# Stage a of a two-layer network with one tap fewer on VectorE, and the bias of its first chunk taken from the products of the first rows

## What was changed

A tile more (place 1) is in `SHARED`, so that VectorE makes 44 sums a chunk and not 45; its ninth tap is a product of ScalarE and an addition of GpSimd. Two of the three products that GpSimd made for the accumulating DMAs (`SENT_BY_POOL`) are ScalarE's now. The order of additions, splits, loads and carries is another on GpSimd and on the DMA queue of SyncE. In the first chunk the bias is no longer the product of the raw weights with the shift (27 small products of TensorE): the split rows get two more columns that hold minus the mean, and their product with the scaled weights is the bias. The products of the rows have two places in PSUM in turn, and rows and centres stand at other steps.

```diff
@@ -254,9 +254,12 @@
         wq_raw = turned_place[:, 0:T * 3 * CH].rearrange("p (t o) -> p t o", t=T)
         rows = turned_place[:, T * 3 * CH:T * (3 * CH + 2 * W)].rearrange("p (t n) -> p t n", t=T)
 
-        rows_high, rows_low = x_high[:, 1, :, 0:2 * W], x_low[:, 1, :, 0:2 * W]
+        minus = early("minus", [P, T, 2])
+        WITH_SHIFT = 2 * W + 2
+        rows_high, rows_low = x_high[:, 1, :, 0:WITH_SHIFT], x_low[:, 1, :, 0:WITH_SHIFT]
+        shift_high, shift_low = rows_high[:, :, 2 * W:WITH_SHIFT], rows_low[:, :, 2 * W:WITH_SHIFT]
...
-        rows_split = early_sem("a_rows_split")
+        rows_split, shift_ready = early_sem("a_rows_split"), early_sem("a_shift")
...
 
 
@@ -316,7 +319,7 @@
...
-                nc.scalar.copy(rows_high, rows).then_inc(rows_cast, 1)
+                nc.scalar.copy(rows_high[:, :, 0:2 * W], rows).then_inc(rows_cast, 1)
...
-                nc.gpsimd.tensor_tensor(rows_low, rows, rows_high.bitcast(F32), ALU.subtract).then_inc(rows_split, 1)
+                nc.gpsimd.tensor_tensor(rows_low[:, :, 0:2 * W], rows, rows_high[:, :, 0:2 * W].bitcast(F32), ALU.subtract
+                                        ).then_inc(rows_split, 1)
+                nc.gpsimd.memset(minus[:], -1.0).then_inc(rows_split, 1)
...
@@ -350,15 +355,15 @@
...
-            SHARED, WITH_VECTOR = [2, 3, 5], 2
+            SHARED, WITH_VECTOR = [1, 2, 3, 5], 2
 
             SENT = [(1, 2), (0, 0), (0, 1), (0, 2), (1, 0), (1, 1)]
             SENT_BACK = [(1, 2)]
-            SENT_BY_POOL = [(0, 0), (0, 1), (1, 0)]
+            SENT_BY_POOL = [(0, 0)]
             LINKS = 3
             SENT_BUFFERS = 3
-            ADDED = [(0, 6), (1, 3), (0, 7), (1, 4), (2, 5), (1, 5), (1, 6), (1, 7), (0, 3), (2, 2), (0, 4), (2, 3), (0, 5)]
-            ADDED_BACK = [(0, 6), (1, 3), (0, 7), (1, 4), (2, 5), (1, 5), (1, 6), (1, 7)]
+            ADDED = [(2, 3), (0, 5), (0, 6), (0, 7), (1, 3), (1, 4), (1, 5), (2, 5), (1, 6), (1, 7), (2, 1), (0, 3), (2, 2), (0, 4)]
+            ADDED_BACK = [(2, 3), (0, 5), (0, 6), (0, 7), (1, 3), (1, 4), (1, 5), (2, 5), (1, 6), (1, 7)]
...
 
@@ -369,10 +374,10 @@
...
-            FIRST_CENTRE_AT = {1: 0, 4: 1, 8: 2, 11: 3, 14: 4, 17: 5}
-            PRODUCT_AT = {0: [(0, 7, 1)], 1: [(1, 4, 1)], 2: [(2, 5, 1)], 3: [(1, 5, 1)], 5: [(1, 6, 1)], 9: [(1, 7, 1), (0, 3, 0), (2, 2, 0)], 12: [(0, 4, 0), (2, 3, 0)], 14: [(0, 5, 0)], 17: [(0, 6, 0), (1, 3, 0)]}
-            SENT_AT = {7: [(0, 2, 0)], 15: [(1, 1, 0), (1, 2, 0)]}
-            FIRST_ROWS_AT = {0: (0,), 2: (1,), 4: (2,), 5: (3,), 6: (4, 5), 7: (6, 7), 8: (8,)}
+            FIRST_CENTRE_AT = {1: 0, 3: 1, 8: 2, 10: 3, 14: 4, 17: 5}
+            PRODUCT_AT = {0: [(0, 7, 1)], 1: [(1, 3, 1)], 2: [(1, 4, 1)], 3: [(1, 5, 1)], 4: [(2, 5, 1)], 6: [(1, 6, 1), (1, 7, 1)], 7: [(2, 1, 0)], 9: [(0, 3, 0), (2, 2, 0)], 11: [(0, 4, 0)], 12: [(2, 3, 0)], 15: [(0, 5, 0), (0, 6, 0)]}
+            SENT_AT = {9: [(0, 1, 0), (0, 2, 0)], 12: [(1, 0, 0)], 15: [(1, 1, 0)], 17: [(1, 2, 0)]}
+            FIRST_ROWS_AT = {0: (0,), 2: (1,), 3: (2,), 4: (3,), 5: (4,), 6: (5,), 7: (6,), 8: (7,), 9: (8,)}
...
 
@@ -394,8 +399,8 @@
             up = [banks[:, h, :] for h in range(2)]
             acc = [banks[:, 2 + 2 * i:4 + 2 * i, :].rearrange("p a n -> p (a n)") for i in range(2)]
             turned = banks[:, 6, :]
-            row_ps, bias_ps = turned[:, 0:2 * W], turned[:, 2 * W:2 * W + QT]
             gram_ps = banks[:, 7, 0:PAIRS * HC]
+            row_ps = [banks[:, 7, PAIRS * HC:PAIRS * HC + WITH_SHIFT], turned[:, 0:WITH_SHIFT]]
...
@@ -518,22 +523,21 @@
                         for i in range(2):
                             carry_turned(C - 1, i)
                             load_window(sp, i)
+                    if c > 0:
+                        carry_turned(c - 1, 1)
+                        carry_turned(c - 1, 0)
+                        store_lead(c - 1)
+                        carry_turned(c - 1, 2)
+                        carry_pooled(c - 1, 0)
+                        carry_turned(c - 1, 4)
                     if 0 < c and c + 1 < C:
                         load(c + 1)
                     if c > 0:
-                        carry_turned(c - 1, 2)
-                        carry_turned(c - 1, 0)
-                        store_lead(c - 1)
-                        carry_turned(c - 1, 3)
-                        carry_pooled(c - 1, 0)
-                        carry_turned(c - 1, 4)
                         store_pooled(c - 1, 0)
                         carry_pooled(c - 1, 1)
-                    if c < C:
-                        carry_turned(c, 1)
-                    if c > 0:
+                        carry_turned(c - 1, 3)
+                        store_pooled(c - 1, 1)
                         carry_turned(c - 1, 5)
-                        store_pooled(c - 1, 1)
                 for i in range(T - 1):
                     sp.wait_ge(v_stored[i], C * 16)
                 sp.wait_ge(lead_stored, (C + 1) * 16)
@@ -546,18 +550,20 @@
 
                     t = ORDER[i]
                     pe.wait_ge(w_split, i + 1)
-                    after(pe, row_kept, i)
-                    for k in range(T):
-                        nc.tensor.matmul(bias_ps[:, i:i + 1], wq_raw[:, k, columns(t)], gn0[:, 2:3],
-                                         start=(k == 0), stop=(k == T - 1))
+                    if i == 0:
+                        pe.wait_ge(gram_cleared, 1)
+                        pe.wait_ge(shift_ready, 2)
+                    after(pe, row_kept, i - 1)
                     for k in range(T):
                         for j, (w, _, xp) in enumerate(passes):
-                            last = nc.tensor.matmul(row_ps, w[:, k, columns(t)], xp[:, k, :],
+                            last = nc.tensor.matmul(row_ps[i % 2], w[:, k, columns(t)], xp[:, k, :],
                                                     start=(k == 0 and j == 0), stop=(k == T - 1 and j == 2))
                     last.then_inc(row_ready, 1)
 
                 def project(c, j):
                     t, h = ORDER[j // 2], j % 2
+                    if c == 0:
+                        pe.wait_ge(w_split, j // 2 + 1)
                     after(pe, u_written, c * STEPS + j - 1)
                     for k in range(T):
                         for i, (w, xp, _) in enumerate(passes):
@@ -580,8 +586,6 @@
                     pe.wait_ge(turned_kept, (c * KT + min(2 * p + 2, KT)) * len(PIECES) - (r1 != R))
                     if p == 0:
                         after(pe, gram_added, c)
-                    if p == 0 and c == 0:
-                        pe.wait_ge(gram_cleared, 1)
                     for r in range(r0, r1):
                         for s in range(2):
                             h = 2 * p + s
@@ -597,7 +601,7 @@
                         if c == 0:
                             for i in FIRST_ROWS_AT.get(j, ()):
                                 project_first_rows(i)
-                        if c == 0 and j == QT:
+                        if c == 0 and j == QT + 1:
                             pe.wait_ge(row_kept, QT)
                         project(c, j)
                         if j in GRAM_AT:
@@ -638,6 +642,8 @@
             @block.scalar
             def _(act):
                 act.wait_ge(weights_loaded, 32)
+                act.wait_ge(rows_split, 2)
+                nc.scalar.activation(shift_high, minus[:], ACT.Copy, scale=gn0[:, 0:1]).then_inc(shift_ready, 1)
                 for t in ORDER:
                     nc.scalar.activation(w_high[:, :, columns(t)], wq_raw[:, :, columns(t)], ACT.Copy, scale=gn0[:, 1:2]
                                          ).then_inc(w_cast, 1)
@@ -646,10 +652,10 @@
                 def keep_first_rows(i):
                     t = ORDER[i]
                     act.wait_ge(row_ready, i + 1)
-                    nc.scalar.copy(bias[:, t:t + 1], bias_ps[:, i:i + 1]).then_inc(bias_kept, 1)
+                    nc.scalar.copy(bias[:, t:t + 1], row_ps[i % 2][:, 2 * W:2 * W + 1]).then_inc(bias_kept, 1)
                     act.wait_ge(bias_kept, i + 1)
                     to = image(lead[:, 0:2 * W]) if t == LEAD else u[:, place(t), 0:2, 1:1 + W]
-                    nc.scalar.activation(to, image(row_ps), ACT.Identity, bias=bias[:, t:t + 1]).then_inc(row_kept, 1)
+                    nc.scalar.activation(to, image(row_ps[i % 2][:, 0:2 * W]), ACT.Identity, bias=bias[:, t:t + 1]).then_inc(row_kept, 1)
 
                 def evict(c, j):
                     t, h = ORDER[j // 2], j % 2
@@ -698,6 +704,8 @@
                 def sent_product(c, e, i):
                     n = sends.index((c, e, i))
                     wait_free(act, n)
+                    if i == min(n for tile, n in SENT if tile == e and (tile, n) not in SENT_BY_POOL):
+                        wait_window(c, POOLED[e])
                     tap_product(sent[:, n % SENT_BUFFERS], POOLED[e], DVE_TAPS[i]).then_inc(sent_by_scalar, 1)
 
                 def pool_product(c, e, i):
```

(41 more changed lines are left out.)

## The computation

```python
# x: (2, 384, 128, 128)
x = x + _L0_conv_ref(_gn(x), ...)      # layer 0
x = x + _L1_conv_ref(_gn(x), ...)      # layer 1
# within _L0_conv_ref
qkv = jnp.einsum('bchw,oc->bohw', x, w_qkv)
qkv = _dwconv3x3(qkv, w_dw)
q, k, v = jnp.split(qkv, 3, axis=1)
q = _l2norm(q)
k = _l2norm(k)
attn = jnp.einsum('bhcn,bhdn->bhcd', q, k) * temperature
```

## Baseline

| | us |
|---|---|
| timed runs before (2) | median 1505.4 (1492.8 and 1517.99) |
| the profiled execution, its own time | 1489.36 |
| its span on the slowest core | 1487.5 |
| VectorE busy | 1307.9 (88%) |
| TensorE busy | 1237.8 (83%) |
| GpSimd busy | 1079.0 (73%) |
| ScalarE busy | 1070.8 (72%) |
| additions of GpSimd into y in stage a (48, mean 2508 ns) | 120.4 |

### Profiler output for the unedited kernel

How to read it: one execution, slowest core, us unless ns; L and a number is a source line. 1 busy time by engine, 2 the same in 40 slices (tenths; PEclk the granted TensorE clock), 3 DMA queues, 4 the chain that set the end, 5 groups by cost and what they waited for, 6 DMA issues and landing times. The chain is left out here.

```text
span 1487.5 us, 21064 instructions; the slowest of 8 cores (1478.3 to 1487.5 us)
## 1 busy us (share of the span) xinstructions
PE 1237.8 (83%) x7551; PEld 973.7 (65%) x7551; DVE 1307.9 (88%) x1355; ACT 1070.8 (72%) x1634; POOL 1079.0 (73%) x591
## 2 busy tenths in 40 slices
PE   0039788889898899888898898886899999998996
PEld 0028566667676677676676676665677778897773
DVE  4765899999999999999999999997999996217998
ACT  1024779988889988889988889986467666458873
POOL 2001788898889899889889899877677777337874
PEclk9999999999999999999999999996999999999998
DMA  8951756655755755755755755453967773000012
GB/s 279 323 181 44 165 148 164 168 168 147 179 164 140 189 158 139 198 151 140 202 147 137 205 141 142 124 130 83 306 227 258 244 252 131 1 1 1 38 43 90
DMA packets 107643, 228.59 MB, mean 154 GB/s; under 512 B 6340, under 2 KB 59156, under 8 KB 107412
## 3 DMA queue, kind: packets, MB, share of 16 engines
q1 hardware_dynamic: 87028, 152.75, 31.0%
q0 software_dynamic: 19824, 73.93, 23.1%
q10 hardware_dynamic: 688, 0.58, 0.2%
HBM read 129.58 MB, written 31.59 MB: 108 GB/s over the span
## 5 line engine op out<-in xcount | busy, mean ns | idle before, releaser
L910 DVE SCALAR_TENSOR_TENSOR banks<-arena,taps,banks 128x1024 f32<-128x1024 f32 x624 | 767.0, 1284 | 31.4 <-ACT banks L687 23.4
L841 POOL TENSOR_TENSOR pool_y<-pool_y,product 128x1024 f32<-128x1024 f32 x160 | 404.9, 2540 | 31.3 <-DMA pool_y<-sent 21.9
L564 PE MATMUL banks<-x_high,wq_high 128*128 128x512 f32 x864 | 362.4, 419 | 0.0
L564 PE MATMUL banks<-x_high,wq_low 128*128 128x512 f32 x864 | 344.6, 399 | 0.0
L564 PE MATMUL banks<-x_low,wq_high 128*128 128x512 f32 x864 | 344.3, 399 | 0.0
L687 ACT ACTIVATE product<-arena,taps 128x1024 f32<-128x1024 f32 x208 | 234.3, 1163 | 17.7 <-POOL pool_y L841 17.0
L669 ACT ACTIVATE arena<-banks,bias 128x512 f32<-128x512 f32 (+1 forms) x256 | 176.3, 691 | 34.0 <-PE banks L564 21.1
L564 PEld LDWEIGHTS banks<-x_low,wq_high 128*128 128x128 f32 x864 | 164.6, 190 | 40.6
L564 PEld LDWEIGHTS banks<-x_high,wq_high 128*128 128x128 f32 x864 | 165.3, 191 | 34.9 <-ACT arena L669 1.1
L564 PEld LDWEIGHTS banks<-x_high,wq_low 128*128 128x128 f32 x864 | 165.6, 192 | 30.7
L575 PE MATMUL banks<-consts,y 128*128 128x128 f32 x768 | 123.1, 284 | 71.1 <-ACT qkT L727 65.1
(11 more groups left out here) (172 smaller groups left out, 2155.4 us busy)
## 6 DMA issues: line engine op xcount, KB each, us to landing
pool_y<-sent POOLq DMA_DIRECT2D x96, 512.0 KB, 4.8
a_x<-in_x SPq DMA_DIRECT2D x16, 1536.0 KB, 7.8
x<-in_x SPq DMA_DIRECT2D x16, 1536.0 KB, 10.5
x_high<-in_x POOLq DMA_DIRECT2D x15, 1536.0 KB, 9.9
v_scratch<-pool_y SPq DMA_DIRECT2D x32, 512.0 KB, 3.5
arena<-v_scratch SPq DMA_DIRECT2D x16, 1024.0 KB, 7.1
arena<-in_x SPq DMA_DIRECT2D x9, 1536.0 KB, 25.6
arena<-arena SPq DMA_DIRECT2D x88, 128.0 KB, 3.5
```

The lines of the kernel that those rows point to most:

```text
L564: last = nc.tensor.matmul(up[h], w[:, k, columns(t)], xp[:, c % 2, k, h * HALF:(h + 1) * HALF], start=(k == 0 and i == 0), stop=(k == T - ...
L841: nc.gpsimd.tensor_tensor(pool_y[:, e], pool_y[:, e], product[:, n % PRODUCTS], ALU.add).then_inc(pooled, 1)
L910: nc.vector.scalar_tensor_tensor(image(to), shifted(t, tap), taps[:, t, tap:tap + 1], image(acc[d % 2]), ALU.mult, ALU.add).then_inc(done, 1)
```

## Expected

VectorE was taken to bound stage a after the first chunk. 16 us from fewer sums plus 5 us from the first chunk made 21 us off about 1,490 us; with an upward allowance 1,473 us, 1,455 to 1,498 us in 8 of 10.

## On the chip

The edit saved 1.0% of the run time.

| | us |
|---|---|
| timed, the changed kernel (11 runs) | median 1476.75 (lowest 1474.36) |
| timed, the kernel before (10 runs, the same chips) | median 1491.51 (lowest 1486.96) |
| ratio | 0.9899, 95% interval 0.9873 to 0.9926 |
| the changed kernel's span on its slowest core | 1475.0 |

The kernel became 1.0% faster, about 15 us. The medians are over all runs, in some of which the cores of one die took some 40 us longer at a lower granted clock; the ratio is of the other runs alone.

What follows compares the result with a forecast made beforehand.

Steps and rivals of the forecast that it cites:

- an allowance of 4 us upward: Whole kernel: added to the forecast time because the two timed runs before differ by 25 us.
- That VectorE sets the pace in the chunks after the first: Middle of stage a: VectorE is the pacing engine, busy 297.19 of 300 us, with 45 sums or 57.8 us a chunk.
- GpSimd stayed level: Stage a chunks: GpSimd gains one addition of 2.51 us and loses two products of 1.31 us each.
- The price of a sum, 1.28 us: VectorE in stage a: dropping one of 45 sums a chunk saves that sum's 1.28 us, all on the path.
- In 16 chunks: Stage a: the sum saved counts in all 16 chunks, 20.5 us in total.
- A fifth off for waits, 4 us: Stage a: waits made by ScalarE's tighter, strictly ordered work take a fifth of the sums' gain, leaving 16 us.
- The first chunk, 5 us: First chunk: without nine tiles' bias products on TensorE and with an earlier second centre, VectorE gets work sooner, 5 us.
- the part given to the order: First chunk: the second centre made earlier helps VectorE get work sooner; no separate size within the 5 us.
- The way to the other side, ScalarE: Stage a: ScalarE's waits for y stay, 3.4 us comes on top; chunk 59.1 us, end about 1,511 us; no separate chance.
- Its load had been counted too high: ScalarE in stage a: load of 50.2 us a chunk becomes 53.6 us, fitting a 56.5 us chunk with under 3 us spare.

## Looking back

### Why the prediction was right on the whole, and where its steps were off

The forecast was a gain of 21 us and 1,473 us; the measured medians are 1491.51 and 1476.75 us, a ratio of 0.9899. The main cause is in stage a, 13.3 us on the mean of the cores, in two parts: one VectorE sum fewer in each chunk, and 27 small bias products fewer on TensorE in the first chunk. With the sum put back alone stage a took 6.9 us more; with the bias products put back alone it took 6.5 us more. That the forecast time lies within 4 us of the measured one is in part luck: the terms add up to 21 us, 8 us more than the traces show in stage a, and an allowance of 4 us upward for the two timed runs' scatter, no part of the mechanism, made up for half of it.

**That VectorE sets the pace in the chunks after the first.** Right. A chunk took 55.16 us on every core before, and 54.17 us with a sum fewer, and 55.16 us again with the sum put back. GpSimd stayed level, as forecast: 49.2 us busy a chunk before and 49.4 us now, worked out from 267.51 and 273.50 us in 300.

**The price of a sum, 1.28 us.** This term was mis-sized: a sum's duration was taken for its place in the order. Next to a neighbour that it doesn't depend on, a sum starts 1.19 us after the one ahead although it lasts 1.28 us; the two overlap in the trace. Three pairs of sums of the changed kernel show it, the first of two that depend on each other, the second of two that don't, the third again of two that do:

```profile
977.91 2.68 DVE L919 SCALAR_TENSOR_TENSOR banks<-arena,taps,banks 128x1024 f32<-128x1024 f32 x2
...
980.77 2.47 DVE L919 SCALAR_TENSOR_TENSOR banks<-arena,taps,banks 128x1024 f32<-128x1024 f32 x2
...
999.50 2.61 DVE L919 SCALAR_TENSOR_TENSOR banks<-arena,taps,banks 128x1024 f32<-128x1024 f32 x2
```

The length of a pair less the last one's 1.28 to 1.29 us is the distance between the starts: 1.39, 1.19 and 1.32 us. The same goes for the chunk: 45 times 1.284 are 57.8 us, and the measured chunk was 55.16 us. The Trainium skill, in "VectorE: DVE Perf Modes" under "The DRAIN you can't avoid", says: "A next op that is not held starts earlier". The trace agrees, with 1.19 us from start to start against 1.28 us of duration. And the sum that went was one that stood between two sums of one accumulator, so that without it the later waits for the one right ahead and starts 1.39 us after it. That gives back 0.19 us: 1.19 - 0.19 = 1.00 us, and 0.99 us were measured. With four more such pairs a chunk and not one sum more the chunk took 54.70 instead of 54.17 us, 0.13 us a pair. Why some pairs cost 0.13 and others 0.19 us isn't shown. The same section of the Trainium skill has eight copies at 13.88 us both with a semaphore after each and with one only after the last, and says that "the semaphore costs nothing extra here"; in this kernel the wait on the sum right ahead costs 0.13 or 0.19 us, and the measurement decides.

**In 16 chunks.** Off: only the 14 between the first and the fifteenth Gram addition gave it, 14 x 0.99 = 13.9 us. With the sum put back the start of the stage was as long (104.6 against 104.5 us); VectorE waits there anyway.

**A fifth off for waits, 4 us.** The kind was right and the size was too small. Waits of 0.7 to 2.2 us in every fourth chunk, 5.1 us in all, made up most of the 5.6 us that the 14 chunks fell short on the mean (13.9 - 8.3), and the end of the stage became 1.5 us longer. VectorE waits for the centre tap of the fourth tile, which ScalarE makes, but not for ScalarE's load as a whole: with 2 us a chunk less work for ScalarE behind this centre the 14 chunks took 764.7 us against 764.1, and with 0.9 us less ahead of it 761.1. ScalarE does 11 us of work between the third tile's centre and the fourth's there, one of the two moved products among it. At the end, ScalarE now makes three products and not two between the centre of the lead tile and the square of the last tile. VectorE's waits there, the first for that centre and the second for that square, in the changed kernel's timeline:

```profile
1007.56 1.29 DVE L959 SCALAR_TENSOR_TENSOR banks<-arena,consts,banks 128x1024 f32<-128x1024 f32 x1 [4.13 <-ACT banks L771]
...
1012.34 0.25 DVE L963 TENSOR_REDUCE rn<-squares 128x6 f32<-128x96 f32 x1 [2.17 <-ACT junk L723]
```

and in the kernel before:

```profile
1023.38 1.29 DVE L946 SCALAR_TENSOR_TENSOR banks<-arena,consts,banks 128x1024 f32<-128x1024 f32 x1 [2.66 <-ACT banks L764]
...
1026.45 0.25 DVE L950 TENSOR_REDUCE rn<-squares 128x6 f32<-128x96 f32 x1 [0.46 <-ACT junk L715]
```

Both are longer, by 1.47 and 1.71 us on this core, the slowest. Over the eight cores the first is hardly longer (2.97 against 2.75 us on the mean) and the second is 2.17 or 2.18 us on every core against 0.46 or 0.47. ScalarE's work there, in the changed kernel and then in the kernel before:

```profile
1006.32 1.13 ACT L771 ACTIVATE banks<-arena,consts 128x1024 f32<-128x1024 f32 x1
1007.38 3.22 ACT L693 ACTIVATE product<-arena,taps 128x1024 f32<-128x1024 f32 x3
1011.16 1.06 ACT L723 ACTIVATE junk<-y 128x1024 f32<-128x1024 f32 x1 [0.56 <-POOLq L860]
```

```profile
1022.14 1.13 ACT L764 ACTIVATE banks<-arena,consts 128x1024 f32<-128x1024 f32 x1
1023.20 2.18 ACT L687 ACTIVATE product<-arena,taps 128x1024 f32<-128x1024 f32 x2
1025.27 1.05 ACT L715 ACTIVATE junk<-y 128x1024 f32<-128x1024 f32 x1
```

The square starts 4.84 us after the centre and not 3.13 us: 1.71 us later, of which it waits 0.56 us for GpSimd, which adds the first of the three products into the last tile. With the sum put back alone the second wait was as long (2.17 to 2.19 us), so it comes with the rest of the change, such as the new order of products, and not with the sum less. But the first had shrunk to 1.4 us on the mean, and the end took 33.3 us, as before. So it takes both, the rest of the change and the sum less, to make the end longer. That the moved product is the cause of the second wait was not tried by itself.

**The first chunk, 5 us.** Nearly right: 6.5 us (6.4 us from the first sum to the first Gram addition, 0.1 us ahead of it). The reason was right too, except for the part given to the order. The bias products held TensorE for 0.8 us a tile, and with them put back alone the stretch from the clearing to the first Gram addition went back from 116.0 to 122.7 us, where it had been 122.5 us before. So they are all of this gain. The second centre earlier and the rows one by one gave 0.8 us, and the first sum came 1.0 us later than before; both are less than the cores differ among themselves.

**The way to the other side, ScalarE.** It did not come. This rival had a chunk of 59.1 us if ScalarE's waits for VectorE's y stayed and its three new products came on top. These waits were not a fixed cost but slack: they fell from 28.5 to 10.1 us in 300 us, while ScalarE's busy time rose from 260.54 to 279.06 us. Its load had been counted too high as well, with the chunk: it was 47.9 us a chunk before and 50.4 us after, not 50.2 and 53.6.

The sum by what was measured: 13.9 - 5.6 - 1.5 + 6.4 + 0.1 = 13.3 us. It is below the forecast 21 us because the sum was priced too high and in two chunks too many (20.5 instead of 13.9 us), and because the waits took 7.1 us and not 4.

### What to carry to other kernels

- On an engine that never waits, price an operation by the distance between starts in the stretch, not by its duration, and look at which neighbours the removal brings together.
- Idle time of an in-order engine that feeds the pacing one may be slack, but it doesn't cover a run of work placed ahead of the one instruction that the other needs. Look at the longest run between two hand-overs, in the chunk with the most work, and not only at the busy share.
- A few small products count in full where their engine feeds the pacing one and is itself full: the removal of 0.8 us a tile, 7 us in all, gave 6.5 us.

### What the runs showed of the hardware beyond what was expected

On VectorE the scalar-tensor-tensor over 128x1024 fp32 lasts 1.28 us, but starts 1.19 us after an independent one, and 1.32 or 1.39 us after one that it waits for. The regularity is striking: in chunks that are neither those with waits nor next to them the period was 54.17 us within 0.03 us on all eight cores, except for one chunk with a wait of its own, at mean granted TensorE clocks of 0.94 to 0.98 on one chip and of 0.88 to 0.96 on another. So effects of half a microsecond a chunk can be read from the marks of one profile where the timed runs' interval is wider than the effect.
